# Swapping the operands of the attention product in three of four attention stages

**Profile.** The page is one execution under the profiler, slowest core; times in us unless marked ns, Lnnn a source line. Parts: engine busy times, 40 slices in busy tenths (PEclk is TensorE's granted clock), DMA queues, the critical chain, the costliest instruction groups (busy, mean ns, idle before and its releaser), DMA issues. The chain is left out here.

```text
span 4493.5 us, 46256 instructions
## 1 busy us (share of the span) xinstructions
PE 4078.9 (91%) x15540; PEld 2541.0 (57%) x15540; DVE 3499.5 (78%) x3524; ACT 2771.2 (62%) x5175; POOL 2936.4 (65%) x1494
## 2 busy tenths in 40 slices
PE   6879999989869999999999999999999999999978
PEld 3665485778645555555555555555555555555533
DVE  2563342433159999999999999999999999999971
ACT  1341132123247877878877878878778788787741
POOL 1000000000039999999999999999999999999960
PEclk8878978766869999999999999999999999999996
DMA  2001000000022232322322323223223233232210
GB/s 64 1 1 24 8 1 26 1 19 1 1 98 90 104 121 91 125 100 91 135 91 100 125 91 116 110 90 134 91 93 130 92 109 117 90 128 98 85 50 8
DMA packets 51719, 342.64 MB, mean 76 GB/s; under 512 B 19911, under 2 KB 29808, under 8 KB 34908
## 3 DMA queue, kind: packets, MB, share of 16 engines
q1 hardware_dynamic: 51484, 339.69, 20.6%
HBM read 336.42 MB, written 3.24 MB: 76 GB/s over the span
## 5 line engine op out<-in xcount | busy, mean ns | idle before, releaser
L1701 POOL TENSOR_TENSOR m_hid<-m_hid,m_bcs 128x864 f32<-128x864 f32 x1024 | 2039.2, 2016 | 140.5 <-DVE m_hid L1693 74.0
L1693 DVE TENSOR_TENSOR_SCAN m_hid<-ps,m_hid 128x864 f32<-128x864 f32 x1024 | 1950.2, 1941 | 14.8 <-ACT ps L1612 6.2
L1612 ACT ACTIVATE ps<-m_dt,m_a_neg 128x280 f32<-128x280 f32 x3072 | 1339.9, 484 | 493.6 <-DVE m_hid L1693 490.2
L1723 PE MATMUL ps<-m_hid,ident 128*128 128x512 f32 (+1 forms) x4096 | 1591.0, 528 | 7.7 <-POOL m_hid L1701 7.7
L1723 PEld LDWEIGHTS ps<-m_hid,ident 128*128 128x128 f32 x4096 | 771.3, 190 | 684.3 <-issue 515.6
L1679 POOL TENSOR_TENSOR m_hid<-m_dtu,m_bcs 128x864 f32<-128x864 f32 x448 | 896.0, 2018 | 288.2 <-DVE m_dtu L1544 288.2
L277 POOL MEMSET at_v<- 108x2244 f32 x3 | 5.9, 1967 | 825.9 <-POOLq L121 825.9
L1618 PE MATMUL ps<-m_proj,ident 80*128 80x288 f32 x1152 | 373.9, 424 | 99.1 <-DVE m_hid L1659 34.1
L1670 DVE TENSOR_TENSOR m_hid<-m_dtu,ps 128x864 f32<-128x864 f32 x384 | 386.4, 1034 | 4.9 <-PE ps L1618 4.9
L1618 PEld LDWEIGHTS ps<-m_proj,ident 80*128 80x128 f32 x1152 | 199.4, 190 | 270.7 <-issue 220.9
L1463 DVE SCALAR_TENSOR_TENSOR m_cv<-ps,m_w_conv,m_cv 128x280 f32<-128x280 f32 (+2 forms) x576 | 251.5, 492 | 21.3 <-ACT m_cv L1449 16.7
(11 more groups left out here) (258 smaller groups left out, 4456.7 us busy)
## 6 DMA issues: line engine op xcount, KB each, us to landing
m_bcs<-bc_rows SPq DMA_DIRECT2D x128, 2304.0 KB, 11.9
m_w_next<-in_m_w_scan SPq DMA_DIRECT2D x16, 313.5 KB, 9.1
m_w_in<-in_m_w_in SPq DMA_DIRECT2D x16, 288.0 KB, 3.4
m_w_gate<-in_m_w_in SPq DMA_DIRECT2D x16, 288.0 KB, 14.5
patches<-in_patches SPq DMA_DIRECT2D x6, 576.0 KB, 6.6
moe_w<-in_moe_w SPq DMA_DIRECT2D x2, 1296.0 KB, 11.0
f_w<-in_f_w SPq DMA_DIRECT2D x4, 576.0 KB, 4.8
bc_rows<-m_proj SPq DMA_DIRECT2D x64, 36.0 KB, 1.5
```

The source lines that it names most:

```text
L1612: last = act.activation(d[:, :, 1:], images(dt[:, Q % 2, j, :])[:, :, 1:], ACT.Exp, scale=a_neg[:, j, n:n + 1])
L1693: dve.tensor_tensor_scan(v, wide(DECAY + 2 * (n % 2)), v, 0.0, ALU.mult, ALU.add).then_inc(scanned.sem, 1)
L1701: pool.tensor_tensor(hid[:, n, :, :], hid[:, n, :, :], bc(bcs[:, Q % 2, ST + n:ST + n + 1, :], [128, JC, Q4]), ALU.mult).then_inc(read_out ...
L1723: last = pe.matmul(wide(YB)[:, lo:hi], ident[:, :], v[:, lo:hi], start=False, stop=n == ST - 1, skip_group_check=True)
```

**Old kernel.**

| what | value |
|---|---|
| span of the profiled execution | 4493.5 us |
| busy: TensorE, VectorE, ScalarE, GpSimd | 4078.9, 3499.5, 2771.2, 2936.4 us |
| granted clock of TensorE, 598 to 670 us (second attention) | 0.62 |
| the same, 845 to 917 (third), 1045 to 1118 (fourth) | 0.57, 0.59 |
| busy in 598 to 670: TensorE, VectorE, ScalarE | 71.84, 32.80, 29.80 us of 72 |
| one inversion L530, one multiply L539 (108x192) | 233, 358 ns |
| score matmuls L329, second attention | 264 in 12.2 us busy |
| from the start of the last L488 to the first matmul of L592, second attention | 669.75 to 683.78 us |
| from one L488 to the next, second attention | mostly 6.4 or 9.3 us |

**Reference program.**

```python
p = jax.nn.softmax(scores, axis=-1)            # 36 keys for each query
out = jnp.einsum('bnhw,bnwhd->bnhd', p, v_win) # 16 channels a head
out = out.reshape(B, N, C)
return out @ w_proj + b_proj                   # 192 x 192
```

**Modification.** In the three attentions with heads of 16 channels, V is the stationary operand and the turned probabilities move. V's heads have 32 columns, 16 of them zeros, and four heads write the four quarters of the partitions of one PSUM bank, so the output comes as channels by tokens. The sums of the probabilities are taken by VectorE from p in SBUF (sum_up), inverted, widened on GpSimd to 32 columns a head, and spread by TensorE over the same partitions with three matmuls against the identity; ScalarE copies the spread shares to SBUF, and VectorE multiplies PSUM by them into out_t (divide_out). The turning of the output and its copy go. The projection contracts 3 chunks of 128 rows, half of them zeros, where it contracted 2 of 96; its weights are laid out so, and the blend of weights before the fourth attention has one operation more.

```diff
-            VW = D + 1 if heads16 else D
+            VW = 32 if heads16 else D
-            TURN_BANKS = (4, 5, 7) if heads16 else (4, 5, 4)
+            TURN_BANKS = (4, 5, 4)
...
-                            pool.memset(v_all[:, :, :, :], 1.0).then_inc(ones_set.sem, 1)
+                            pool.memset(v_all[:, :, :, :], 0.0).then_inc(zeros_set.sem, 1)
+                            for t in range(NT):
+                                pool.wait_ge(recip.sem, recip.at(t + 1))
+                                if t >= 2:
+                                    pool.wait_ge(spread_made.sem, spread_made.at(t - 1))
+                                pool.tensor_copy(wide[:, t % 2, :, :, :],
+                                                 bc(rtot[:, t % 2, :].rearrange("p (b s) -> p s b", s=3).unsqueeze(3),
+                                                    [TW, 3, 4, VW])).then_inc(widened.sem, 1)
...
                         def attend(t):
                             if t:
                                 pe.wait_ge(o_copied.sem, o_copied.at(t))
...
+                                if heads16:
+                                    last = pe.matmul(ps[r:r + VW, 6, chunk * TW:(chunk + 1) * TW], v_all[:, t, head, :],
+                                                     pt[:, head, :], start=True, stop=True, skip_group_check=True)
...
+                        def spread_sums(t):
+                            pe.wait_ge(widened.sem, widened.at(t + 1))
+                            if t:
+                                pe.wait_ge(spread_copied.sem, spread_copied.at(t))
+                            for chunk in range(3):
+                                last = pe.matmul(ps[:, 7, chunk * TW:(chunk + 1) * TW], wide[:, t % 2, chunk, :, :],
+                                                 ident[:TW, :TW], start=True, stop=True)
+                            last.then_inc(spread_made.sem, 1)
...
-                            if t:
+                            if t and not heads16:
                                 turn_out(t - 1)
                             turn(t)
                             attend(t)
-                        turn_out(NT - 1)
+                            if heads16:
+                                spread_sums(t)
...
+                        def copy_spread(t):
+                            act.wait_ge(spread_made.sem, spread_made.at(t + 1))
+                            if t >= 2:
+                                act.wait_ge(o_copied.sem, o_copied.at(t - 1))
+                            act.activation(shares[:, t % 2, :, :], ps[:, 7, :3 * TW].rearrange("p (s t) -> p s t", s=3),
+                                           ACT.Copy).then_inc(spread_copied.sem, 1)
...
                         for t in range(NT):
                             exps(t)
                             if t:
-                                copy_out(t - 1)
+                                copy_spread(t - 1) if heads16 else copy_out(t - 1)
                             copy_turned(t)
...
+                        def sum_up(t):
+                            dve.wait_ge(exped.sem, exped.at(t + 1))
+                            dve.tensor_reduce(total[:, t % 2, :].rearrange("p (b s) -> p b s", s=3), p[:, t % 2, :, :, :],
+                                              AX.X, ALU.add).then_inc(summed.sem, 1)
+                            dve.wait_ge(summed.sem, summed.at(t + 1))
+                            if t >= 2:
+                                dve.wait_ge(widened.sem, widened.at(t - 1))
+                            dve.reciprocal(rtot[:, t % 2, :], total[:, t % 2, :]).then_inc(recip.sem, 1)
+
+                        def divide_out(t):
+                            dve.wait_ge(o_made.sem, o_made.at(t + 1))
+                            dve.wait_ge(spread_copied.sem, spread_copied.at(t + 1))
+                            dve.tensor_tensor(out_t[:, :, t * TW:(t + 1) * TW],
+                                              ps[:, 6, :3 * TW].rearrange("p (s t) -> p s t", s=3),
+                                              shares[:, t % 2, :, :], ALU.mult).then_inc(o_copied.sem, 1)
...
                         for t in range(NT):
-                            shift(t) if select is None else choose(t)
-                            if t:
-                                scale_out(t - 1)
+                            if heads16:
+                                shift(t)
+                                if t:
+                                    divide_out(t - 1)
+                                sum_up(t)
...
-                wo = sb(st, "w1o", [CP, KC, C])
+                wo = sb(st, "w1o", [128, 3, C])
-                o_t = sb(st, "o1_t", [CP, KC, TP])
+                o_t = sb(st, "o1_t", [128, 3, TP])
...
-        "a1_wo": chunked(i["L1_attn_w_proj"], CP),
+        "a1_wo": chunked(slots(i["L1_attn_w_proj"].T).T, 128),
```

More of the change, by code:

```diff
@@ L219, in place @@
                 return chunk, 64 * g, 2 * g + chunk // 3, chunk % 3
-            heads_by_place = sorted(range(H), key=lambda head: place(head)[2:])
             def even(pair):
@@ L238, in attention @@
                 p = sb(st, name + "_p", [TW, 2, 4, 3, TW])
-                pt = sb(st, name + "_pt", [TW, 4, 3, TW])
+                pt = sb(st, name + "_pt", [TW, H, TW])
                 nmax = sb(st, name + "_nmax", [TW, 2, 4, 3])
                 total = sb(st, name + "_total", [TW, 2, H])
-                rtot = sb(st, name + "_rtot", [TW, H])
-                o = sb(st, name + "_o", [TW, INNER])
+                rtot = sb(st, name + "_rtot", [TW, 2, H])
+                if heads16:
+                    wide = sb(st, name + "_wide", [TW, 2, 3, 4, VW])
+                    shares = sb(st, name + "_shares", [128, 2, 3, TW])
+                else:
+                    o = sb(st, name + "_o", [TW, INNER])
                 if select is not None:
@@ L248, in attention @@
                     nscale = sb(st, name + "_nscale", [128, NQ])
+                summed, widened = S("at_summed"), S("at_widened")
+                spread_made, spread_copied = S("at_spread_made"), S("at_spread_copied")
                 even_made, odd_made = S("at_even_made"), S("at_odd_made")
                 even_filled, odd_filled = S("at_even_filled"), S("at_odd_filled")
-                rotated, ones_set, scale_set = S("at_rotated"), S("at_ones_set"), S("at_scale")
+                rotated, zeros_set, scale_set = S("at_rotated"), S("at_zeros_set"), S("at_scale")
                 scored, maxed, scores_read = S("at_scored"), S("at_maxed"), S("at_scores_read")
@@ L341, in turn @@
                                     pe.wait_ge(p_copied.sem, p_copied.at(3 * t + 1))
-                                for e in range(4 * g, 4 * g + 4):
-                                    last = pe.transpose(ps[:TW, TURN_BANKS[g], e % 4 * TW:(e % 4 + 1) * TW],
-                                                        p[:, t % 2, e // 3, e % 3, :], ident[:TW, :TW])
+                                for head in range(4 * g, 4 * g + 4):
+                                    _, _, b, s = place(head)
+                                    last = pe.transpose(ps[:TW, TURN_BANKS[g], head % 4 * TW:(head % 4 + 1) * TW],
+                                                        p[:, t % 2, b, s, :], ident[:TW, :TW])
                                 last.then_inc(p_turned.sem, 1)
@@ L349, in attend @@
                                 pe.wait_ge(o_copied.sem, o_copied.at(t))
[L350 to L355, removed]
-                            last.then_inc(o_made.sem, 1)
+                            for head in range(H):
+                                if head % 4 == 0:
+                                    pe.wait_ge(p_copied.sem, p_copied.at(3 * t + head // 4 + 1))
+                                chunk, r, _, _ = place(head)
+                                if heads16:
+                                    last = pe.matmul(ps[r:r + VW, 6, chunk * TW:(chunk + 1) * TW], v_all[:, t, head, :],
+                                                     pt[:, head, :], start=True, stop=True, skip_group_check=True)
+                                else:
+                                    last = pe.matmul(ps[:TW, 6 + head // 6, head % 6 * D:(head % 6 + 1) * D],
+                                                     pt[:, head, :], v_all[:, t, head, :], start=True, stop=True)
+                            last.then_inc(o_made.sem, 1)
+                        def spread_sums(t):
[6 more added lines that the diff above has]
+                            last.then_inc(spread_made.sem, 1)
                         def turn_out(t):
@@ L382, in _ @@
                             attend(t)
-                        turn_out(NT - 1)
+                            if heads16:
+                                spread_sums(t)
+                        if not heads16:
+                            turn_out(NT - 1)
                     @block.scalar
@@ L416, in copy_out @@
```

(75 more changed lines are left out.)

**Effect.** Run time went down by 0.55%.

The changed kernel takes 4469.24 us, the median of five runs (4463.84 to 4475.23), beside 4490.82 us for the kernel before on the same chip: a ratio of 0.9945, with a 95% interval of 0.9929 to 0.9962. The profiled execution has a span of 4467.4 us.

What follows compares the result with a forecast made beforehand. TensorE was taken to bound the three attentions before, a VectorE and ScalarE loop after. Steps -12 and -3, stage ends -7.5, projection +16, loads and blend +1 sum to -5.5: 4484 us, between 4471 and 4502.

Steps and rivals of the forecast that it cites:

- TensorE bounds the three stages now: Three attentions, kernel before: TensorE busy nearly all of 598 to 670 us; ten-step runs total 232.5 us, 7.75 a tile.
- its rival: V's product: column groups do not overlap, TensorE stays the bound at some 8.3 us a tile, about 4513 us; slower given 0.24.
- About 2 us a tile of TensorE's work go: V's product in the attentions: with V stationary and four column groups overlapping, TensorE loses about 2 us a tile.
- Then a loop through VectorE and ScalarE sets the pace: Attention steps after the change: VectorE and ScalarE work in turn, 7.35 us a step, thirty steps 220 us.
- about 0.4 of handing over: 7.35 us: Each attention step: about 0.4 us for passing work between operations, included in the 7.35 us loop.
- forecast to lose 15 us: Thirty attention steps: 12 us less than now, and 3 more because each first step lacks copy and multiply.
- the forecast sum of -5.5: Whole kernel: -12 - 3 - 7.5 + 16 + 1, or -5.5 us, giving 4484 us.
- The ends of the stages and the projection: Last maximum to projection: about 2.5 us less each, 7.5 in all; projection 10.7 to 16 us, 16 more in three stages.
- The +1 for wider loads and the blend of weights: Wider loads and the weight blend: together add about 1 us to the kernel.
- if the column groups do not overlap ... 4513 us: V's product: each matmul moves 108 columns for 17, TensorE stays the bound at some 8.3 us a tile; slower given 0.24.

**Why the prediction had the direction and the cause of the pace, and missed the size.**

The prediction was 4484 us with a range of 4471 to 4502; the time was 4469.24 us.

**The main cause.** In the kernel before, V's product made 12 heads' worth of short matmuls, 24 a tile, each moving 17 columns behind a load of 108, and TensorE's granted clock over these stages was only 0.57 to 0.63. TensorE needed 6.4 to 9.3 us a tile and set the pace, with 4.4 us of the slow tiles in V's product. The change moves 108 columns past loads of 32, in overlapping groups: 1.1 us a tile at the full clock and 1.3 at half. Thereby TensorE needs at most 7.8 us even at half clock, and VectorE and ScalarE set the pace at 6.89 us in most tiles: the thirty steps between the tiles' row maxima took 207.1 us where they had taken 232.5. With the old product alone put back into the changed kernel the steps took 294.7 us at a clock of 0.53, and the time was 4563.88 us. With that old product moving 108 columns in place of 17, more work, the clock was 0.90 to 0.94, the steps took 208.9 us and the time was 4458.46 us. The same widening in the kernel before gave 4392.88 us, 1.9% less than before, and steps of 161.6 us. So what the old product cost is chiefly the low clock that came with its short matmuls. The change gets away from it by a product that takes little even at half clock and by a somewhat higher clock (0.69 to 0.71). The other parts of the change (sums on VectorE, spreading, longer projection) are together a price, not a gain.

**"TensorE bounds the three stages now"** was right by the busy times, but the prediction took the average of 7.75 us a tile as a mixture that it didn't have to explain, and never asked what made the clock low. Nor did it ask what TensorE would need at half clock after the change. There it had some luck: that is 7.78 us, above the loop's 6.89, and at that length all through the thirty steps would take some 230 us by estimate, hardly less than before. Behind each attention's first step the clock was 0.50 in six steps, four of them the long ones, and 0.66 to 1.00 in the other 21. Not asking also made it misjudge its rival (below).

**"About 2 us a tile of TensorE's work go"** was right: from 3.3 to 1.1 us in the second attention.

**"Then a loop through VectorE and ScalarE sets the pace"** was right: with the sum left out the loop's step fell to 5.56 us, the thirty steps to 177.6 and the time to 4437.60 us. Its size was wrong, and this is the step that failed: to the pieces of the loop it added "about 0.4 of handing over: 7.35 us". The pieces measure 1.28 + 0.42 + 0.50 + 1.49 + 0.23 + 1.45 + 1.51 = 6.88 us, and the loop takes 6.89, so the handing over costs nothing in the sum. In the trace an operation can start a little before the recorded end of the earlier one on its engine (the sum begins at 624.58 us, within the multiply's 624.17 to 624.67), and between engines there are gaps of about as much (0.11 us from the copy's end to the multiply). The thirty steps were forecast to lose 15 us and lost 25.4; that is 10 of the 21 us between the forecast sum of -5.5 and the -26.1 by which the two profiled spans differ.

**The ends of the stages and the projection**: forecast -7.5 and +16, measured -11.9 and +11.3. The sum of the two was +8.5 and is -0.6, another 9 us, so these two terms were mis-sized as well. (The +1 for wider loads and the blend of weights has no row, and no run shows it apart.) The forecast raised the whole projection by half; but it begins at half clock in both kernels (a matmul every 0.64 us) and then the clock rises (every 0.32), and the added matmuls fell into the full-clock part (10.7 to 14.5 us in the second attention, where 24 matmuls at the full clock throughout took 8.0 in the widened kernel before).

**The strongest way to the other side, "if the column groups do not overlap ... 4513 us"**, was mispriced. They do overlap (1.08 us a tile against 2.41 when all heads are written to one group), but with one group the time was 4467.15 us and the ratio to before 0.9962, beside 0.9945 with four, since TensorE then had a clock of 0.90 to 0.94 and its work still fitted under the loop. The prediction priced the rival at the old mixture of clocks, as if the clock were a property of the stage. The runs show it changing with the product.

**Not a source of the gain**: with two transposes a tile put back on TensorE's list the time was 4461.74 us, a ratio of 0.9953 beside 0.9945, so the TensorE time of the removed turning of the output is not where the gain came from.

**Open**: by what rule the clock is granted. The runs show what it was beside which product, not why. In the changed kernel itself, the shorter product and the clock's rise from about 0.6 to 0.7 come together; no run parted the two there. The runs with altered products give outputs that are not the attention's, but altered values don't explain their clocks: in the second attention, the first that the change touches, all that TensorE reads up to the projection is the true probabilities, sums, queries, keys and V in every altered form of the changed kernel's product, and yet its clock there was 0.53 with 17 columns moved, 0.94 with 108, 0.94 with one group and 0.71 in the change.

**What to carry to other kernels.**

Where an engine is busy all the time and steps of equal work have two lengths, read the granted clock of the stretch before counting its work: here 12 steps of 6.4 us (clock 0.77) and 15 of 9.3 (0.50) did the same. A try that makes the suspected matmuls longer, though it adds work, can tell in one run whether work or clock is the price: moving 108 columns for 17 took the kernel before from 4483 to 4393 us, more than the whole rebuilding gained (its output is not the attention's, so it measures the price and is no kernel to use as it stands). Ask also what TensorE would need at half clock, where another engine is to take over the pace. The loop through the engines here could be summed from its durations alone; an allowance of 0.4 us a step for handing over hid some 10 us of a gain of 21.6.

**What the runs showed of the hardware that wasn't expected.**

- TensorE was busy for 71.84 of 72 us in the second attention and still was granted only 0.62 of its clock. With the same number of matmuls and equally wide loads, but 108 moved columns for 17, it was granted 0.95. The page "TensorE: Matmul & The Clock Gate" of the Trainium skill, section "Part 1: The HAM clock gate", knows two levels of this gate, half and full. The rows agree (the same 24 score matmuls take 1.43 or 0.83 us).
- At the full clock 24 matmuls with loads of 108 columns take 2.37 to 2.41 us with 17 columns moved and 2.44 to 2.50 us with 108: the longer streams were nearly free.
- Four groups of columns brought 24 matmuls from 2.41 to 1.08 us at the full clock, 2.2 times, not four.
